# Delta heads: eight small transfers of zeros clear M's diagonal blocks in place of GpSimd's masked copies

## The chip, the cores and the metric

The kernel runs as one program on one core of a Trainium2 chip. The metric is the device time of one execution in microseconds. The kernel before takes 2490.13 us, the median of three runs (2487.48 to 2493.46).

## What is computed

The reference is a two-layer decoder. Its first layer begins with a gated delta rule over 16 key heads, each with two value heads; the change is inside it. For each chunk of tokens the reference solves with a unit lower triangular matrix:

```python
decay = jnp.where(tri, jnp.exp(jnp.where(tri, diff, 0.0)), 0.0)
M = jnp.where(tri_s, jnp.einsum('bhnci,bhndi->bhncd', k_b, k) * decay, 0.0)
Tinv = jax.scipy.linalg.solve_triangular(eye + M, jnp.broadcast_to(eye, M.shape), lower=True)
u = Tinv @ v_b
w = Tinv @ (k_b * jnp.exp(g)[..., None])
...
def step(S, inp):
    u_i, w_i, a_i, qg_i, kd_i, gl_i = inp
    v_new = u_i - w_i @ S
    o_i = qg_i @ S + a_i @ v_new
    S = S * jnp.exp(gl_i)[..., None, None] + jnp.einsum('bhck,bhcv->bhkv', kd_i, v_new)
    return (S, o_i)
```

The batch is 4, the sequence 256 and the width 256. After this layer come a context mixing, a routed feed-forward, a latent attention, a cross attention and a dequantised MLP; the change does not touch them.

## The kernel before, in words

`delta_heads` runs 16 steps, one for each key head, as five instruction streams written out by hand (one each for SP, TensorE, ScalarE, VectorE and GpSimd). The streams meet only in semaphores. Each stream does a first part, two steps written out, a loop over pairs of steps, and two last steps written out; a step is `body(s, more, prev)`, where `nxt` is the next head, whose projections, convolutions and norms are done within the current step, and `prev` the head before, whose output is finished there. Chunks are 128 tokens here, so a head has two chunks and two value heads: four groups g, each of 128 partitions by 4 batches x 128 columns.

The steps around the change, for one head:

- TensorE forms the products of the keys with each other (KK) and of queries and keys (KQ). VectorE masks them (L1002, L1006), ScalarE takes exponentials of the decays into E, and VectorE builds M from E and the masked products, 16 instructions (L1017), one semaphore count `m_ready` for each group. GpSimd builds `at` from E (L1138) and the scaled output of the head before (L1127, in the tile shown as L2T), then makes C, a copy of M in which the eight 16 x 16 blocks on the diagonal are zero (L1143, mask `off_blocks`, one instruction for each group).
- The diagonal blocks are inverted by substitution. SP waits for all of M, stores the eight blocks to the scratch tensor scr_d in DRAM (L545, eight transfers of 16 KB), waits for them, and loads them back as prob (L547), one small problem to a partition. VectorE, after scaling the values (L1026) and the convolution for the next head's keys (L877 to L881), does the 15 rows of the substitution (L1036, L1038): row i multiplies an i x i piece, so the instructions have 1, 4, 9, ... 225 elements. SP waits for the last one, stores inv to scr_t (L549), waits, and loads its blocks into the diagonal of TdT (L552, eight transfers). The rest of TdT was set to zero once.
- TensorE meanwhile does the next head's projections (L585), the output of the head before (L619, L631) and the z projection (L609). Then it waits for `t_loaded` and `c_ready` and multiplies C with TdT (L640), which opens the block-wise solve; ScalarE empties each result.
- GpSimd next squares the next head's keys and queries (L1104). The squares have no buffers of their own: they are written into M, which is free once M has been stored and copied. So GpSimd waits for `d_stored` and `c_ready` first, and for the SiLU on ScalarE that makes the keys. TensorE sums the squares by a product with ones (L593), from which the norms come.

The queue of SP is one stream: whatever it waits for holds up all transfers behind it. Within a step its order is g_row, the eight stores, prob, the store of inv, the eight loads, then the weights of the next heads.

Of the kernel before, what the change touches and what calls it, by code (L numbers as in the profile page):

```python
# [18 lines left out]
P = 128  # L19
# [134 lines left out]
def constants(nc, K):  # L154

    with ExitStack() as ctx:
        t = Tools(nc, ctx, "c_")
        made, loaded = t.sem("made"), t.sem("loaded")
        block = ctx.enter_context(nc.Block())

        @block.sync
        def _(sp):
            for c in range(NC):
                sp.dma_start(K["xs"][:, c * B:(c + 1) * B, :],
                             K["x_dram"].rearrange("b (c p) d -> c p b d", p=P)[c]).then_inc(loaded, 16)
            sp.wait_ge(loaded, 16 * NC)

        @block.gpsimd
        def _(pool):
            n = 0  # L170
            for name in ("ident", "ones", "upper", "strict_lower", "off_blocks"):
                pool.memset(K[name][:, :], 0.0 if name == "ident" else 1.0).then_inc(made, 1)
                n += 1
            pool.memset(K["minus_half"][:, :], -0.5).then_inc(made, 1)
            pool.wait_ge(made, n + 1)

            pool.affine_select(out=K["ident"][:, :], in_=K["ident"][:, :], compare_op=ALU.not_equal, fill=1.0,
                               base=0, pattern=[[-1, P]], channel_multiplier=1)

            pool.affine_select(out=K["upper"][:, :], in_=K["upper"][:, :], compare_op=ALU.is_ge, fill=0.0,  # L180
                               base=0, pattern=[[1, P]], channel_multiplier=-1)

            pool.affine_select(out=K["strict_lower"][:, :], in_=K["strict_lower"][:, :], compare_op=ALU.is_gt,
                               fill=0.0, base=0, pattern=[[-1, P]], channel_multiplier=1)

            v = K["off_blocks"][:, :].rearrange("p (b j) -> p b j", j=16)
            pool.affine_select(out=v, in_=v, compare_op=ALU.is_ge, fill=0.0, base=-16,
                               pattern=[[-16, P // 16], [0, 16]], channel_multiplier=1).then_inc(made, 1)
            pool.wait_ge(made, n + 2)


# [60 lines left out]
SUB = 16  # L252
# [120 lines left out]
def delta_heads(nc, K):  # L373
# [34 lines left out]
    with ExitStack() as ctx:  # L408
# [28 lines left out]
        E = [t.sb(f"E{g}", [P, B * P]) for g in range(NG)]  # L437
        M_all = t.sb("M", [P, NG, B * P])
        M = [M_all[:, g, :] for g in range(NG)]
        C = [t.sb(f"C{g}", [P, B * P]) for g in range(NG)]  # L440
        KX = [t.sb(f"KX{j}", [P, B * P]) for j in range(4)]
        at = [t.sb(f"at{g}", [P, B * P]) for g in range(NG)]
        prob = t.sb("prob", [P, SUB, SUB])
# [10 lines left out]
        KKm, KQm, X, Y = KX[0:2], KX[2:4], KX[0:2], KX[2:4]  # L454
        usil, ufac, oS, S = nLT, L2T, nL, carried
        first_order = ogT[0:VR]
        sq = [M[0:2], M[2:4]]
        to_sub = K["scr_d"]
        from_sub = K["scr_t"]

# [4 lines left out]
        y_read = [t.sem(f"y_read{a}") for a in range(VR)]  # L465
        (setup, w_loaded, wz_loaded, f_mul, wo_loaded, conv_done, silu_done, sq_done, rn_ready, sc_ready,
         g_loaded, e_raw, e_abs,
         e_ready, m_ready, at_ready, c_ready, d_stored, d_loaded, sub_done, t_stored, t_loaded,
         u_ready, u_sq, f_part, f_pow, f_ready, uf_ready, dve_sem, taps_in, dve_first, x_ready) = (
            t.sem(s) for s in (  # L470
                "setup", "w_loaded", "wz_loaded", "f_mul", "wo_loaded", "conv_done", "silu_done", "sq_done",
                "rn_ready",
                "sc_ready", "g_loaded", "e_raw", "e_abs", "e_ready", "m_ready", "at_ready", "c_ready", "d_stored",
                "d_loaded", "sub_done", "t_stored", "t_loaded", "u_ready", "u_sq", "f_part", "f_pow",
                "f_ready", "uf_ready", "dve", "taps_in", "dve_first", "x_ready"))
        W_out = K["W_out"].rearrange("(h r p) n -> p h r n", r=VR, p=P)
# [1 line left out]
        unit = lambda a, b: a[:, b * P:(b + 1) * P]  # L478
        block_of = lambda a, k: a[:, :, :].rearrange("p g (b t) -> p (g b) t", b=B)[
            SUB * k:SUB * (k + 1), :, SUB * k:SUB * (k + 1)]  # L480
        tokens4 = lambda a, c, b: a[:, b * T + c * P:b * T + (c + 1) * P]
        over = lambda mask: broadcast(mask[:, :], 1, B)
        col4 = lambda v, c: broadcast(v[:, c * B:(c + 1) * B], 2, P)
# [27 lines left out]
        def _(sp):  # L511
# [25 lines left out]
            def body(s, more, prev):  # L537
                h = s.pair * 2 + s.parity
                if more:
                    sp.wait_ge(e_raw, s.count(NG, NG))  # L540
                    load_g_rows(h + 1)

                sp.wait_ge(m_ready, s.count(NG, NG))
                for k in range(NSUB):
                    sp.dma_start(to_sub[:, k].rearrange("u i j -> i u j"), block_of(M_all, k)).then_inc(d_stored, 16)  # L545
                sp.wait_ge(d_stored, s.count(16 * NSUB, 16 * NSUB))
                sp.dma_start(prob[:, :, :], to_sub.rearrange("u k i j -> (u k) i j")).then_inc(d_loaded, 16)  # L547
                sp.wait_ge(sub_done, s.count(1, 1))
                sp.dma_start(from_sub.rearrange("u k i j -> (u k) i j"), inv[:, :, :]).then_inc(t_stored, 16)  # L549
                sp.wait_ge(t_stored, s.count(16, 16))  # L550
                for k in range(NSUB):
                    sp.dma_start(block_of(TdT_all, k), from_sub[:, k].rearrange("u i j -> i u j")  # L552
                                 ).then_inc(t_loaded, 16)

                front.wait_full(sp, s, z_fill(more, 3))
                sp.dma_start(w_out[:, :, :], W_out[:, h, :, :]).then_inc(wo_loaded, 16)
                if more:
                    load_late(h + 1)
                    if not (isinstance(h, int) and h + 2 >= HK):
                        load_w(h + 2)  # L560
# [2 lines left out]
            sp.wait_ge(t_loaded, 16 * NSUB * HK)  # L563
            sp.wait_ge(d_stored, 16 * NSUB * HK)
            sp.wait_ge(t_stored, 16 * HK)

        @block.tensor
        def _(pe):
# [105 lines left out]
            def body(s, more, prev):  # L674
# [21 lines left out]
                fill_z(s, more)  # L696

                pe.wait_ge(t_loaded, s.count(16 * NSUB, 16 * NSUB))
                pe.wait_ge(c_ready, s.count(NG, NG))
                for pair in range(2):  # L700
                    gs = (2 * pair, 2 * pair + 1)
                    for g in gs:
                        four(s, names["LT", g], lambda b: unit(C[g], b), lambda b: unit(TdT[g], b))
                        four(s, names["L", g], lambda b: unit(TdT[g], b), lambda b: unit(C[g], b))
                    for g in gs:
                        work.wait_emptied(pe, s, names["LT", g])
                        work.wait_emptied(pe, s, names["L", g])
                        four(s, names["L2T", g], lambda b: unit(nL[g % 2], b), lambda b: unit(nLT[g], b))
# [389 lines left out]
        def _(pool):  # L1098
# [31 lines left out]
            def body(s, more, prev):  # L1130
# [7 lines left out]
                    pool.tensor_tensor(at[g][:, :], E[g][:, :], KQm[c][:, :], ALU.mult).then_inc(at_ready, 1)  # L1138
                if prev:
                    output_factor(prev, 1)  # L1140
                for g in range(NG):
                    pool.wait_ge(m_ready, s.count(NG, g + 1))
                    pool.tensor_tensor(tile4(C[g]), tile4(M[g]), over(K["off_blocks"]), ALU.mult).then_inc(c_ready, 1)  # L1143
                if more:
                    pool.wait_ge(d_stored, s.count(16 * NSUB, 16 * NSUB))
                    pool.wait_ge(c_ready, s.count(NG, NG))
                    square(nxt, 0)
                    square(nxt, 1)
                    norm_pow(nxt)
# [1383 lines left out]
def program(nc, dram, out, stages=range(6)):  # L2533
    K = dict(dram)
    with ExitStack() as ctx:
        keep = Tools(nc, ctx, "k_")
        K["xs"] = keep.sb("xs", [P, NT, DIM])
        K["xnT"] = keep.sb("xnT", [P, KC, TOK])
        for name in ("ident", "ones", "upper", "strict_lower", "off_blocks"):
            K[name] = keep.sb(name, [P, P])  # L2540
        K["minus_half"] = keep.sb("minus_half", [P, 2 * NT])
        K["scr_d"] = nc.dram_tensor("scr_d", (NC * VR * B, NSUB, SUB, SUB), F32, kind="Internal").ap()
# [78 lines left out]
```

## Time and profile before

| | |
|---|---|
| median of three runs | 2490.13 us |
| profiled execution | 2491.58 us |
| its span | 2489.5 us |
| TensorE busy | 2218.8 us (89%) |
| VectorE busy | 1577.8 us (63%) |
| ScalarE busy | 1299.9 us (52%) |
| GpSimd busy | 650.7 us (26%) |
| copies into C, L1143 | 64, 93.1 us in all |
| waits of SP for the substitution, L549 | 259.3 us in 16 |

The delta heads take the span from some 35 us to some 1460 us. The 16 steps are alike but for the first (nothing is left from a head before) and the last (no head follows). Busy shares are averages over stages of different kinds, so what an edit is worth has to be read from the wait that ends last at its place. In the rows, PE is TensorE, PEld its weight loads, DVE VectorE, ACT ScalarE, POOL GpSimd and SPq the queue of SP; d_ stands before the names of this stage.

### The profile page before, as it was taken

The page shows a single profiled execution, that of the slowest core. Times are in us where ns is not written, and L with a number is a line of the kernel's source. Part 1 is how long each engine was busy: PE and PEld are TensorE (multiplying, and loading weights), DVE is VectorE, ACT ScalarE, POOL GpSimd, SP SyncE. Part 2 cuts the span into 40 slices and gives each one's busy share as a digit, 9 for nine tenths or more (in the row PEclk, how much of TensorE's full clock was granted, in tenths as well). Part 3 has the DMA queues.
Part 4 walks back from the last instruction along what each step waited for, and adds up shares of the span by engine and source line. Part 5 has one row for each costly group of instructions (what it writes and reads, how often), then busy time and mean ns, then how long its engine had stood idle before and what let it go on. Part 6 is the DMA issues. An engine that isn't in the chain of part 4 may idle for free. (4 is left out here: it accounts for less than half of the span.)

```text
span 2489.5 us, 40380 instructions
## 1 busy us (share of the span) xinstructions
PE 2218.8 (89%) x14004; PEld 1858.6 (75%) x14004; DVE 1577.8 (63%) x2819; ACT 1299.9 (52%) x3145; POOL 650.7 (26%) x393
## 2 busy tenths in 40 slices
PE   5699999999999999999999874999789987999977
PEld 3588778777877877887788764888656663999966
DVE  5756866786696678668667426555456666555543
ACT  4365565566556656655665442333245553666642
POOL 0333432444243234424333311000034432000010
PEclk9799999999999999999999886999999998999989
DMA  2111101211110121011010001111010000000010
GB/s 90 53 33 56 43 24 55 60 40 27 56 48 20 54 60 44 22 56 45 24 54 18 14 11 31 50 50 40 18 26 25 25 13 30 0 0 0 0 38 17
DMA packets 144868, 85.42 MB, mean 34 GB/s; under 512 B 85492, under 2 KB 123382, under 8 KB 144696
## 3 DMA queue, kind: packets, MB, share of 16 engines
q1 hardware_dynamic: 144696, 83.23, 11.8%
q8 instruction: 95, 1.56, 0.3%
q14 instruction: 77, 0.63, 0.1%
HBM read 77.82 MB, written 5.37 MB: 33 GB/s over the span
## 5 line engine op out<-in xcount | busy, mean ns | idle before, releaser
L753 ACT ACTIVATE d_padded<-d_f 64x256 f32<-64x256 f32 x512 | 193.8, 379 | 233.6 <-PE d_f L585 222.8
L786 ACT ACTIVATE d_KX<-d_y 128x512 f32<-128x512 f32 x256 | 152.8, 597 | 145.1 <-PE d_y L647 145.1
L1120 POOL TENSOR_TENSOR d_fb<-d_fb,k_minus_half 128x8 f32<-128x8 f32 x32 | 53.7, 1677 | 522.4 <-DVE d_fb L979 522.4
L2181 ACT ACTIVATE y_e<-y_s,y_nmax 128x256 f32<-128x256 f32 x256 | 119.0, 469 | 101.8 <-DVE y_nmax L2255 101.8
L2255 DVE TENSOR_REDUCE y_nmax<-y_s 128x2 f32<-128x512 f32 x128 | 88.6, 692 | 108.8 <-PE y_s L1185 108.8
L609 PE MATMUL d_f<-a_w_z,k_xnT 128*128 128x256 f32 x512 | 121.0, 391 | 17.3 <-ACT d_z L766 12.8
L2101 PEld LDWEIGHTS y_o<-y_v,y_pT 128*128 128x128 f32 x1024 | 125.5, 193 | 13.8 <-issue 12.7
L609 PEld LDWEIGHTS d_f<-a_w_z,k_xnT 128*128 128x128 f32 x512 | 96.7, 193 | 47.9 <-ACT d_z L766 18.4
L2101 PE MATMUL y_o<-y_v,y_pT 128*128 (+1 forms) x1024 | 129.7, 253 | 1.4 <-ACT y_pT L2192 1.3
L1138 POOL TENSOR_TENSOR d_at<-d_E,d_KX 128x512 f32<-128x512 f32 x64 | 121.6, 1929 | 4.9 <-DVE d_KX L1006 4.9
L1036 DVE TENSOR_TENSOR d_prod<-d_inv,d_prob 128x1 f32<-128x1 f32 (+14 forms) x240 | 113.3, 472 | 11.2 <-DMA d_prob<-scr_d 3.5
L631 PE MATMUL d_w<-d_w_out,d_ogT 128*128 128x256 f32 x512 | 117.1, 388 | 0.6
L585 PE MATMUL d_f<-a_w_v,d_quarters 128*128 128x512 f32 x256 | 116.9, 600 | 0.0
L1057 DVE TENSOR_TENSOR d_nLT<-d_w,d_z 128x512 f32<-128x512 f32 x32 | 22.1, 692 | 146.3 <-PE d_w L640 145.9
L631 PEld LDWEIGHTS d_w<-d_w_out,d_ogT 128*128 128x128 f32 x512 | 98.4, 195 | 16.0 <-issue 2.7
L1079 DVE TENSOR_TENSOR d_nLT<-d_w,d_nL 128x512 f32<-128x512 f32 x32 | 22.0, 688 | 129.4 <-PE d_w L640 129.4
L1104 POOL TENSOR_TENSOR d_M<-d_kT 128x512 f32<-128x512 f32 x32 | 49.4, 1561 | 193.4 <-ACT d_kT L761 193.4
L1127 POOL TENSOR_TENSOR d_L2T<-d_nLT,d_fo 128x512 f32<-128x512 f32 x64 | 92.6, 1467 | 5.8 <-DVE d_fo L984 5.8
L1143 POOL TENSOR_TENSOR d_C<-d_M,k_off_blocks 128x512 f32<-128x512 f32 x64 | 93.1, 1482 | 2.5 <-DVE d_M L1017 2.5
L879 DVE SCALAR_TENSOR_TENSOR d_vT<-d_padded,d_tap,d_vT 128x1024 f32<-128x1024 f32 x64 | 92.1, 1440 | 2.3
L1183 PE MATMUL y_s<-y_khl,y_qm 128*128 128x256 f32 x256 | 83.3, 325 | 10.8 <-DVE y_s L1167 10.8
L585 PEld LDWEIGHTS d_f<-a_w_v,d_quarters 128*128 128x128 f32 x256 | 45.7, 189 | 61.7 <-issue 37.3
(423 smaller groups left out, 6291.4 us busy)
## 6 DMA issues: line engine op xcount, KB each, us to landing
d_g_row<-g_rows SPq DMA_DIRECT2D x32, 512.0 KB, 4.6
a_w_k<-W_qkvz SPq DMA_DIRECT2D x16, 512.0 KB, 5.0
a_w_q<-W_qkvz SPq DMA_DIRECT2D x16, 512.0 KB, 5.9
a_w_v<-W_qkvz SPq DMA_DIRECT2D x16, 512.0 KB, 6.8
a_w_z<-W_qkvz SPq DMA_DIRECT2D x16, 256.0 KB, 3.5
d_w_out<-W_out SPq DMA_DIRECT2D x16, 256.0 KB, 2.8
f_w<-W1T SPq DMA_DIRECT2D x22, 128.0 KB, 2.2
f_w<-W3T SPq DMA_DIRECT2D x22, 128.0 KB, 2.3
```

Source lines behind the costliest of these rows:

```text
L585: last = pe.matmul(bank[:, :], own, w_in[min(j, 2)][:, k, :], start=(k == 0), stop=(k == KC - 1))
L609: last = pe.matmul(front.bank(s, f)[:, i * 256:(i + 1) * 256], xnT[:, k, columns(2 * j + i)], w_in[3][:, k, :], start=(k == 0), stop=(k == ...
L631: last = pe.matmul(work.bank(s, base + YO + j)[:, i * 256:(i + 1) * 256], unit(ogT[2 * c + a], b), w_out[:, a, :], start=(a == 0), stop=(a ...
L753: last = act.activation(padded[j % NCB][64 * half:64 * (half + 1), 2 * (f % 2) + i, TAPS - 1:], front.bank(s, f)[64 * i:64 * (i + 1), half ...
L786: act.activation(out[:, :], ybank[a][:, :], ACT.Copy).then_inc(y_read[a], 1)
L879: link(dve.scalar_tensor_tensor(out=y, in0=src[:, :, k:k + T], scalar=w[:, j, k:k + 1], in1=y, op0=ALU.mult, op1=ALU.add))
L1036: ch.link(dve.tensor_tensor(prod[:, 0:i, 0:i], inv[:, 0:i, 0:i], broadcast(prob[:, i, 0:i], 1, i), ALU.mult))
L1127: pool.tensor_tensor(tile4(ufac[g]), tile4(usil[g]), col4(fo[:, g % 2, :], g // 2), ALU.mult).then_inc(uf_ready, 1)
L1138: pool.tensor_tensor(at[g][:, :], E[g][:, :], KQm[c][:, :], ALU.mult).then_inc(at_ready, 1)
L1143: pool.tensor_tensor(tile4(C[g]), tile4(M[g]), over(K["off_blocks"]), ALU.mult).then_inc(c_ready, 1)
L2101: last = pe.matmul(mixed.bank(s, 0)[:, m * XHD:(m + 1) * XHD], pT[b][:, (2 * ck + c) * P:(2 * ck + c + 1) * P], v[:, ck * B + b, bass.ds(h ...
L2181: last = act.activation(e[p][:, m, :], scored.bank(s, b)[:, c * T:(c + 1) * T], ACT.Exp, bias=nmax[p][:, 2 * b + c:2 * b + c + 1], accum_o ...
```

## The change

M's diagonal blocks are cleared in place by eight transfers of zeros, and TensorE reads M instead of C. C, its mask and the four copies of each head are gone; the squares get buffers of their own. The zeros come from a piece of TdT beside its diagonal. The clears are issued by SP once the blocks have been stored and the load of prob is issued; they need no wait on SP of their own. TensorE waits for `m_cleared` where it waited for `c_ready`.

```diff
@@ constants, gpsimd
-            for name in ("ident", "ones", "upper", "strict_lower", "off_blocks"):
+            for name in ("ident", "ones", "upper", "strict_lower"):
...
-            v = K["off_blocks"][:, :].rearrange("p (b j) -> p b j", j=16)
-            pool.affine_select(out=v, in_=v, compare_op=ALU.is_ge, fill=0.0, base=-16,
-                               pattern=[[-16, P // 16], [0, 16]], channel_multiplier=1).then_inc(made, 1)
...
@@ delta_heads
-        C = [t.sb(f"C{g}", [P, B * P]) for g in range(NG)]
+        squared = [t.sb(f"squared{g}", [P, B * P]) for g in range(NG)]
...
-        sq = [M[0:2], M[2:4]]
+        sq = [squared[0:2], squared[2:4]]
...
+        zero_block = TdT_all[:, :, :].rearrange("p g (b t) -> p (g b) t", b=B)[0:SUB, :, SUB:2 * SUB]
...
@@ sync, body
                 sp.dma_start(prob[:, :, :], to_sub.rearrange("u k i j -> (u k) i j")).then_inc(d_loaded, 16)
+                for k in range(NSUB):
+                    sp.dma_start(block_of(M_all, k), zero_block).then_inc(m_cleared, 16)
                 sp.wait_ge(sub_done, s.count(1, 1))
...
@@ tensor, body
                 pe.wait_ge(t_loaded, s.count(16 * NSUB, 16 * NSUB))
-                pe.wait_ge(c_ready, s.count(NG, NG))
+                pe.wait_ge(m_cleared, s.count(16 * NSUB, 16 * NSUB))
...
-                        four(s, names["LT", g], lambda b: unit(C[g], b), lambda b: unit(TdT[g], b))
-                        four(s, names["L", g], lambda b: unit(TdT[g], b), lambda b: unit(C[g], b))
+                        four(s, names["LT", g], lambda b: unit(M[g], b), lambda b: unit(TdT[g], b))
+                        four(s, names["L", g], lambda b: unit(TdT[g], b), lambda b: unit(M[g], b))
...
@@ gpsimd, body
-                for g in range(NG):
-                    pool.wait_ge(m_ready, s.count(NG, g + 1))
-                    pool.tensor_tensor(tile4(C[g]), tile4(M[g]), over(K["off_blocks"]), ALU.mult).then_inc(c_ready, 1)
                 if more:
-                    pool.wait_ge(d_stored, s.count(16 * NSUB, 16 * NSUB))
-                    pool.wait_ge(c_ready, s.count(NG, NG))
                     square(nxt, 0)
```

In the two streams that change, one step inside the loop reads as follows. GpSimd before, from the scaled output of the head before (L2T) to the squares of the next head, which stand in M (line numbers of the kernel before):

```order
L1138 TENSOR_TENSOR d_at<-d_E,d_KX 128x512 [waits d_e_ready]
L1127 TENSOR_TENSOR d_L2T<-d_nLT,d_fo 128x512 [waits d_f_ready]
L1127 TENSOR_TENSOR d_L2T<-d_nLT,d_fo 128x512
L1143 TENSOR_TENSOR d_C<-d_M,k_off_blocks 128x512 [waits d_m_ready] x4
L1145 ISA
L1101 REGISTER_ALU [waits d_c_ready,d_d_stored]
L1104 TENSOR_TENSOR d_M<-d_kT 128x512 [waits d_silu_done]
```

The same place on GpSimd in the change:

```order
L1138 TENSOR_TENSOR d_at<-d_E,d_KX 128x512 [waits d_e_ready]
L1127 TENSOR_TENSOR d_L2T<-d_nLT,d_fo 128x512 [waits d_f_ready]
L1127 TENSOR_TENSOR d_L2T<-d_nLT,d_fo 128x512
L1101 REGISTER_ALU
L1104 TENSOR_TENSOR d_squared<-d_kT 128x512 [waits d_silu_done]
```

The copies stood behind the scaled output and ahead of the squares, and nothing comes in their place; the squares wait for the SiLU alone. On SP the step before has, from the stores of M's blocks (scr_d) to the loads of TdT:

```order
L545 DMA scr_d<-d_M 16x16x16 x7
L546 ISA
L547 DMA d_prob<-scr_d 128x256 [waits d_d_stored]
L549 DMA scr_t<-d_inv 128x256 [waits d_sub_done]
L550 ISA
L552 DMA d_TdT<-scr_t 16x16x16 [waits d_t_stored]
L552 DMA d_TdT<-scr_t 16x16x16 x7
```

And in the change, where the line numbers are three lower behind the deleted ones:

```order
L542 DMA scr_d<-d_M 16x16x16 x7
L543 ISA
L544 DMA d_prob<-scr_d 128x256 [waits d_d_stored]
L546 DMA d_M<-d_TdT 16x16x16 x8
L548 DMA scr_t<-d_inv 128x256 [waits d_sub_done]
L549 ISA
L551 DMA d_TdT<-scr_t 16x16x16 [waits d_t_stored]
L551 DMA d_TdT<-scr_t 16x16x16 x7
```

The eight clears (d_M<-d_TdT) stand between the load of prob and the wait for the substitution, in front of the store of inv.

## Rows read from the trace of the kernel before

**Rows 1.** Waits of TensorE, 60 to 1460 us: total us, times, longest.
```profile
PE d_w L640 <- DMA d_TdT<-scr_t: 15.3, 16, 5.1
```

**Rows 2.** Timeline of TensorE, the inner head's longest wait: start, us, [idle before <-releaser].
```profile
466.88 1.15 PE L640 MATMUL d_w<-d_TdT,d_C 128*128 128x128 f32 x8 [0.81 <-DMA d_TdT<-scr_t]
```

**Rows 3.** Timeline of SP's queue, one inner step.
```profile
528.19 0.34 SPq L547 DMA_DIRECT2D d_prob<-scr_d  x1
545.32 0.34 SPq L549 DMA_DIRECT2D scr_t<-d_inv  x1
547.04 3.77 SPq L552 DMA_DIRECT2D d_TdT<-scr_t  x8
```

**Rows 4.** Timeline of the engines, the same inner step.
```profile
532.39 5.93 POOL L1143 TENSOR_TENSOR d_C<-d_M,k_off_blocks 128x512 f32<-128x512 f32 x4
...
533.44 1.22 DVE L1036 TENSOR_TENSOR d_prod<-d_inv,d_prob 128x1 f32<-128x1 f32 x1
...
534.88 1.01 DVE L1036 TENSOR_TENSOR d_prod<-d_inv,d_prob 128x4 f32<-128x4 f32 x1
...
538.59 0.19 DVE L1036 TENSOR_TENSOR d_prod<-d_inv,d_prob 128x25 f32<-128x25 f32 x1
...
548.39 3.72 PE L609 MATMUL d_f<-a_w_z,k_xnT 128*128 128x256 f32 x16 [0.91 <-ACT d_z L766]
...
552.52 1.16 PE L640 MATMUL d_w<-d_TdT,d_C 128*128 128x128 f32 x8 [0.41 <-DMA d_TdT<-scr_t]
...
556.19 2.03 PE L640 MATMUL d_w<-d_nLT,d_nL 128*128 128x128 f32 x16
```

**Rows 5.** Timeline, the first head; the last row is M in an inner one.
```profile
85.44 10.99 DVE L1017 SCALAR_TENSOR_TENSOR d_M<-d_E,d_s,d_KX 128x128 f32<-128x128 f32 x16
...
90.33 1.30 POOL L1143 TENSOR_TENSOR d_C<-d_M,k_off_blocks 128x512 f32<-128x512 f32 x1 [0.23 <-DVE d_M L1017]
...
96.51 1.27 POOL L1143 TENSOR_TENSOR d_C<-d_M,k_off_blocks 128x512 f32<-128x512 f32 x1 [0.75 <-DVE d_M L1017]
...
104.60 0.18 DVE L1036 TENSOR_TENSOR d_prod<-d_inv,d_prob 128x16 f32<-128x16 f32 x1
...
120.11 2.07 PE L640 MATMUL d_w<-d_TdT,d_C 128*128 128x128 f32 x8 [5.13 <-DMA d_TdT<-scr_t]
...
518.85 4.29 DVE L1017 SCALAR_TENSOR_TENSOR d_M<-d_E,d_s,d_KX 128x128 f32<-128x128 f32 x16
```

**Rows 6.** Timeline, the last head.
```profile
1397.09 4.94 POOL L1143 TENSOR_TENSOR d_C<-d_M,k_off_blocks 128x512 f32<-128x512 f32 x4
1397.38 1.00 DVE L1036 TENSOR_TENSOR d_prod<-d_inv,d_prob 128x1 f32<-128x1 f32 x1 [3.51 <-DMA d_prob<-scr_d]
...
1416.46 1.16 PE L640 MATMUL d_w<-d_TdT,d_C 128*128 128x128 f32 x8 [3.04 <-DMA d_TdT<-scr_t]
...
1421.76 2.02 PE L640 MATMUL d_w<-d_nLT,d_nL 128*128 128x128 f32 x16
```

**Rows 7.** Windows, last head: length, PE, PEld, DVE, ACT, POOL busy, PEclk, DMA, GB/s.
```profile
1413.40:1416.40 3.00, 0.02 (x1) 0.00 (x0) 0.00 (x0) 0.60 (x1) 0.00 (x0) 1.00 0.34 50
1416.40:1421.70 5.30, 5.24 (x32) 5.24 (x33) 0.00 (x0) 1.79 (x3) 0.00 (x0) 0.68 0.11 37
```

**Rows 8.** Windows from one head's first product with TdT to the next's.
```profile
815.09:900.71 85.62, 81.10 (x532) 68.57 (x532) 61.94 (x116) 51.66 (x117) 32.44 (x19) 0.98 0.16 44
900.71:988.19 87.48, 81.18 (x532) 68.61 (x533) 62.30 (x116) 52.11 (x117) 31.68 (x19) 0.98 0.16 44
988.19:1075.46 87.27, 82.73 (x532) 70.21 (x533) 62.11 (x116) 51.54 (x116) 32.59 (x19) 0.96 0.15 43
1075.46:1163.60 88.14, 82.39 (x532) 70.27 (x533) 62.50 (x116) 51.96 (x117) 32.61 (x19) 0.96 0.16 44
```

**Rows 9.** DMA issues: engine, count, KB each, median us to landing.
```profile
d_prob<-scr_d SPq DMA_DIRECT2D x16, 128.0 KB, 2.0
d_TdT<-scr_t SPq DMA_DIRECT2D x128, 16.0 KB, 2.1
```

More of the change, by code:

```diff
@@ L183, in _ @@
             pool.affine_select(out=K["strict_lower"][:, :], in_=K["strict_lower"][:, :], compare_op=ALU.is_gt,
-                               fill=0.0, base=0, pattern=[[-1, P]], channel_multiplier=1)
-            v = K["off_blocks"][:, :].rearrange("p (b j) -> p b j", j=16)
-            pool.affine_select(out=v, in_=v, compare_op=ALU.is_ge, fill=0.0, base=-16,
-                               pattern=[[-16, P // 16], [0, 16]], channel_multiplier=1).then_inc(made, 1)
+                               fill=0.0, base=0, pattern=[[-1, P]], channel_multiplier=1).then_inc(made, 1)
             pool.wait_ge(made, n + 2)
@@ L467, in delta_heads @@
          g_loaded, e_raw, e_abs,
-         e_ready, m_ready, at_ready, c_ready, d_stored, d_loaded, sub_done, t_stored, t_loaded,
+         e_ready, m_ready, at_ready, m_cleared, d_stored, d_loaded, sub_done, t_stored, t_loaded,
          u_ready, u_sq, f_part, f_pow, f_ready, uf_ready, dve_sem, taps_in, dve_first, x_ready) = (
@@ L472, in delta_heads @@
                 "rn_ready",
-                "sc_ready", "g_loaded", "e_raw", "e_abs", "e_ready", "m_ready", "at_ready", "c_ready", "d_stored",
+                "sc_ready", "g_loaded", "e_raw", "e_abs", "e_ready", "m_ready", "at_ready", "m_cleared", "d_stored",
                 "d_loaded", "sub_done", "t_stored", "t_loaded", "u_ready", "u_sq", "f_part", "f_pow",
@@ L565, in _ @@
             sp.wait_ge(t_stored, 16 * HK)
+            sp.wait_ge(m_cleared, 16 * NSUB * HK)
         @block.tensor
@@ L2538, in program @@
         K["xnT"] = keep.sb("xnT", [P, KC, TOK])
-        for name in ("ident", "ones", "upper", "strict_lower", "off_blocks"):
+        for name in ("ident", "ones", "upper", "strict_lower"):
             K[name] = keep.sb(name, [P, P])
```

## The prediction

> **What bounds the kernel now.** I read, in this order: the page's engine shares, the list of waits restricted to the sixteen head steps, the timeline of one inner step with the queue of SP in it, then the first and the last step, and last the windows that show the granted clock of each step.
>
> The change sits in the delta heads, the first 1450 us or so. TensorE is busy nearly throughout there, so an edit is worth only what TensorE waits for. The list of waits shows one wait that the edited code can reach: the matmul at L640 that opens the products with TdT waits for the transfer that brings TdT back, 15.3 us in 16 waits, the longest 5.1 [rows 1]. In the table of waits that is one wait for each head. The first head has 5.13 us of it [rows 5], the last 3.04 [rows 6], so the fourteen inner heads share 15.3 - 5.13 - 3.04 = 7.1 us, up to 0.81 each [rows 2].
>
> What sets the moment at which TdT lands? In an inner step the load of prob leaves SP at 528.19 and SP then stands still until the substitution on VectorE ends, 545.32 [rows 3]; from there to the first product it is 545.32 to 552.52, 7.2 us of store, wait and eight loads, which the change leaves alone. TensorE has by then finished the z matmuls: 548.39 + 3.72 = 552.11, and waits the 0.41 us to 552.52 [rows 4]. So the end of the substitution decides by a few tenths, and VectorE reached it late: prob had landed 2.0 us after its issue [rows 9], at 530.2, but the first row began at 533.44 [rows 4].
>
> The substitution itself is slowed. GpSimd's four masked copies run from 532.39 for 5.93 us; in that stretch the multiplications on 1, 4, 9 and 16 elements take 1.22, 1.01 and twice the like of it (1.00 us each), and right behind it the larger one on 25 elements takes 0.19 [rows 4]. In the first head, where no copy runs beside the rows, the one on 16 elements takes 0.18 [rows 5]. Four rows thus lose 1.22 + 1.01 + 1.00 + 1.00 - 4 x 0.17 = 3.55 us to the copies in each inner step.
>
> **The change part by part.**
>
> *The copies go (64, four a head).* GpSimd itself is waited for by nobody at that place: its next work, the squares, waits for a SiLU on ScalarE, so nothing of the 5.93 us is gained directly. What is gained is VectorE's 3.55 us. Inner step: the substitution ends at 545.32 - 3.55 = 541.8, TdT is there 7.2 us later at 549.0, and TensorE needs it at 552.11. The wait falls away whole with 3.1 us to spare; what is late next is TensorE's own z work, which ScalarE's gates hold (0.91 us of idle before the last group [rows 4]), and that doesn't move. So the gain is the wait, not the 3.55 us: 7.1 us over fourteen steps. All that follows in a step is started by TensorE's products, so the tenths are kept and not given back.
>
> *The first head.* Here the copies lie beside the building of M: sixteen products take 10.99 us against 4.29 in an inner step, and the copies, each of which starts when its quarter of M is done, start at 90.33 to 96.51, three quarters in 6.18 us, 2.06 each, where 4.29 / 4 = 1.07 is the undisturbed one [rows 5]. Without the copies those three quarters take 3 x 0.99 = 3.0 us less. M is stored, reloaded and solved that much earlier; the 5.13 us wait stays, since TdT and the z work both move with VectorE. I count 2.9. (The first quarter is slowed by the products for `at`, which stay.)
>
> *The last head.* VectorE has no convolution there and starts its rows as soon as prob lands; the first of them takes 1.00 us beside the copies [rows 6]. Four rows x 0.83 = 3.3 us earlier is more than the wait of 3.04, so the wait goes. Behind it TensorE runs at a granted clock of 0.68 over 5.30 us, that is partly at 1.2 instead of 2.4 GHz, where it had 1.00 while it idled before [rows 7]. The four groups of products that take 556.19 - 552.52 = 3.67 us in an inner step [rows 4] take 1421.76 - 1416.46 = 5.30 here [rows 6]. The idle time is the only thing that sets the two places apart, so I count the 1.63 as gained with it; bounds 0 and 1.63. Sum for this head 3.04 + 1.63 = 4.7.
>
> *Eight clears on SP's queue.* They stand behind the load of prob and ahead of the store of the inverse. The trace has no transfer from SBUF to SBUF. The nearest row is the load of TdT, of the same shape and also 64-byte pieces written to SBUF: eight issues in 3.77 us [rows 3], 2.1 us to landing [rows 9]. So the clears are issued from 528.5 to 532.3 and landed by 534.4. SP would otherwise wait for the substitution until 541.8, and TensorE asks for cleared blocks at 552.1: the cover is 9 us on the queue and 17 us for TensorE. Cost counted: 0. Below nothing is excluded, for nothing is shortened by a transfer that is added. The upper bound is that the load of prob is held up by all of them, 3.77 + 2.1 - 0.47 = 5.4 us: in the inner steps 3.2 us before VectorE comes and 3.1 at TensorE hide that, in the first head 5.4 is late and in the last 5.4 - 0.3, together +10.5. I take 0, since they are issued after prob.
>
> *The rest at nothing.* The squares get buffers of their own and lose the wait for M's stores: they wait for the SiLU, which comes later. TensorE reads M in the form in which it read C. One memset and one select less at the start: GpSimd is done there while x is still being loaded. One more wait on SP at the end of the layer: long met.
>
> **The sum.** 7.1 + 2.9 + 4.7 = 14.7 us. The profiled execution took 2491.58 us (span 2489.5); less 14.7 it is 2476.9. It lay 1.45 above the median of the runs shown, 2490.13, so the forecast in terms of that median is 2475.4.
>
> **Rivals.**
>
> *The clock eats it.* Inner steps come at a mean granted clock of 0.98 or 0.96. One kind of step takes 85.62 at 0.98 and 87.27 at 0.96, the other (with the loop's branch in it) 87.48 and 88.14 [rows 8]: 1.65 and 0.66 us. Five of the fourteen windows between the first products of head 0 and head 14 are at 0.96. Which step gets the longer spell at 1.2 GHz may change when each is shortened by some tenths. If all were at 0.96 that costs six times 1.65 and three times 0.66, some 12 us: 2487. If none, some 5 us are gained: 2470. For it: the pattern is irregular already. Against: the work in front of each spell (the columns of ones for the norms) stays as it is, so the mix should too.
>
> *The rows are slow for another reason.* If the first four rows were slow by themselves, and the last gap before TdT were TensorE's own, nothing would move: 2490. Against it stand the rows of the first head, 0.18 us for the same shape, and that exactly four rows are slow beside exactly four copies.
>
> *Slower: the clears clog the rings.* The inverse's store and the loads of TdT follow the clears. If a clear took far longer than a load of TdT, they would hold up the very path that decides. The point: the clears must still be running at 541.8 + 3.1 = 544.9, 16.4 us after their start, three times the 5.4 above. At three and a half times (18.9 us) each inner step would start 2.5 us after its z work instead of 0.5: 14 x 2.0 = 28 us, 2518 from these alone. For it: all eight read the same sixteen partitions, and nothing in the trace does so. Against it: eight stores and eight loads of this size keep up with SP's issue.
> The Trainium skill (DMA: Bandwidth & Descriptors, Specifications) speaks for this rival: it says that below 512 bytes a transfer is done as a read, a change and a write. No run here shows that step apart; the load of TdT writes the same 64-byte pieces, and its 2.1 us hold whatever it costs, so by the row the sum stays as it is.
>
> **Chances.** The forecast 0.73, the clock 0.13, other reason 0.07, clogged rings 0.07. About 0.2% (5 us) is what a measurement of this kernel can tell from no change. Faster by more: the forecast and a third of the clock's cases, 0.77; within: the rest of these and the second rival, 0.16; slower: 0.07. The range runs from the good end of the clock with the 2.6 us by which the fastest run shown lies under the median, 2468, to the clock's bad end and the bound of a late prob (2475.4 + 10.5 = 2486), 2487.
>
> **What the profile after would show.** Right: the first four rows of the substitution at 0.2 us in every inner head; SP's wait for the substitution shorter by 3.5 us, less the 3.8 of issue in it; no wait of TensorE for TdT in heads 1 to 15, and still some 5 us in head 0; M in the first head built in some 8 us; L640 at full clock after the last head's z. Wrong: a wait at L640 put down to the clears; a clear that needs over 5 us to land; prob landing later than 2.0 us after its issue; or the same waits as now in spite of short rows.

## The result, and the profile after

The changed kernel takes 2463.76 us, the median of five runs (2459.39 to 2473.54), against 2490.76 for the kernel before in the same rounds (2487.48 to 2493.46): ratio 0.9897, 95% interval 0.9874 to 0.9921, 27.0 us faster. The forecast was 2475.4, faster by 14.7; the time lies 4.2 us below the range of 2468 to 2487. Direction and mechanism held; the sizes of the waits and of the clock's share did not. The profiled execution took 2459.39 us, its span is 2457.7.

The list of TensorE's waits in the delta heads after (total us, times, longest) has one wait where [rows 1] had sixteen; it is the first head's:

```profile
PE d_w L640 <- DMA d_TdT<-scr_t: 7.7, 1, 7.7
```

The inner step after, against [rows 3, 4], in the queue of SP (start, us): the clears (L546) lie between prob and the wait for the substitution.

```profile
516.62 0.34 SPq L544 DMA_DIRECT2D d_prob<-scr_d  x1
517.00 5.18 SPq L546 DMA_DIRECT2D d_M<-d_TdT  x8
530.15 0.36 SPq L548 DMA_DIRECT2D scr_t<-d_inv  x1
531.89 3.76 SPq L551 DMA_DIRECT2D d_TdT<-scr_t  x8
```

The same step on VectorE and TensorE:

```profile
521.85 0.15 DVE L1036 TENSOR_TENSOR d_prod<-d_inv,d_prob 128x1 f32<-128x1 f32 x1
...
523.01 0.17 DVE L1036 TENSOR_TENSOR d_prod<-d_inv,d_prob 128x16 f32<-128x16 f32 x1
...
536.82 3.72 PE L609 MATMUL d_f<-a_w_z,k_xnT 128*128 128x256 f32 x16 [0.91 <-ACT d_z L766]
540.38 1.05 PE L640 MATMUL d_w<-d_TdT,d_M 128*128 128x128 f32 x8
...
543.95 2.03 PE L640 MATMUL d_w<-d_nLT,d_nL 128*128 128x128 f32 x16
```

The four slow rows are gone (0.15 to 0.17 us now), and the first product follows the z matmuls without an idle stretch. From the start of the last z group to that product it is 540.38 - 536.82 = 3.56 us, where it was 552.52 - 548.39 = 4.13 [rows 4]: 0.57 less, though the wait shown before was 0.41.

The first head (against [rows 5]) and the last (against [rows 6]), in the timeline:

```profile
81.32 7.96 DVE L1017 SCALAR_TENSOR_TENSOR d_M<-d_E,d_s,d_KX 128x128 f32<-128x128 f32 x16
...
112.90 1.44 PE L640 MATMUL d_w<-d_TdT,d_M 128*128 128x128 f32 x5 [7.73 <-DMA d_TdT<-scr_t]
...
1387.94 1.05 PE L640 MATMUL d_w<-d_TdT,d_M 128*128 128x128 f32 x8
...
1391.51 2.03 PE L640 MATMUL d_w<-d_nLT,d_nL 128*128 128x128 f32 x16
```

M takes 10.99 - 7.96 = 3.03 us less in the first head. The last head's first four groups take 1391.51 - 1387.94 = 3.57 us where they took 5.30.

The windows from one first product to the next, heads 8 to 11, against [rows 8] (length; busy us of PE, PEld, DVE, ACT, POOL; granted clock; DMA share; GB/s):

```profile
797.68:882.68 85.00, 80.87 (x534) 68.67 (x532) 57.58 (x116) 51.80 (x116) 25.65 (x15) 0.98 0.18 46
882.68:970.21 87.53, 82.13 (x534) 70.36 (x533) 57.68 (x116) 51.92 (x116) 25.44 (x15) 0.96 0.18 45
970.21:1053.63 83.42, 79.29 (x533) 67.10 (x532) 57.28 (x116) 51.82 (x116) 25.35 (x15) 1.00 0.19 47
1053.63:1141.13 87.50, 82.15 (x534) 70.36 (x532) 57.66 (x116) 51.92 (x116) 25.45 (x15) 0.96 0.18 45
```

A short step at a clock of 0.98 takes 85.00 instead of 85.62, and some heads now run at 1.00 throughout, which no inner head did before.

**What the clock does in a head.** Behind the sixteen products with one column of ones (L593; the profile has two records for each) TensorE often runs for a few us at 1.2 GHz, called a spell here. In the timeline after, head 9 has such a spell and head 10 none:

```profile
893.55 3.63 PE L593 MATMUL d_f<-k_ones,d_squared 128*128 128x1 f32 x32
897.04 3.26 PE L647 MATMUL d_y<-d_vpp,d_TdT 128*128 128x128 f32 x16
900.09 2.40 PE L640 MATMUL d_w<-d_KX,d_L2T 128*128 128x128 f32 x16
...
981.08 3.63 PE L593 MATMUL d_f<-k_ones,d_squared 128*128 128x1 f32 x32
984.57 2.03 PE L647 MATMUL d_y<-d_vpp,d_TdT 128*128 128x128 f32 x16
986.44 2.01 PE L640 MATMUL d_w<-d_KX,d_L2T 128*128 128x128 f32 x16
```

The groups behind take 3.26 and 2.40 us instead of 2.03 and 2.01, some 1.6 in all. In windows from 10 to 24 us behind the first product this reads as a granted clock of 0.88 and 1.00:

```profile
892.68:906.68 14.00, 14.00 (x111) 14.00 (x111) 5.13 (x9) 6.78 (x11) 2.90 (x1) 0.88 0.24 76
980.21:994.21 14.00, 13.77 (x121) 13.58 (x120) 5.15 (x9) 7.71 (x13) 2.90 (x1) 1.00 0.25 76
```

Before, two heads had a spell of twice the length; its window in head 10:

```profile
998.19:1012.19 14.00, 14.00 (x97) 14.00 (x96) 6.86 (x10) 5.71 (x9) 3.54 (x2) 0.76 0.20 76
```

Over heads 1 to 13 this window reads 0.88 eleven times and 0.76 twice before, and 0.88 nine times and 1.00 four times after. The clock's whole share I take from the fifteen windows between the sixteen first products: length times (1 - granted clock), summed. This "lost clock" is 39.6 us before and 33.0 after. Both are of one execution, and with the clock read to 0.01 each sum is uncertain by about 1 us.

All timed runs together give a steadier figure, since each has its span and its mean granted clock on record: span x (1 - clock), which takes in the later layers and idle stretches too. It averages 126.9 us in the 67 runs of the kernel before that stand beside the experiments, and 118.2 in ten runs of the change (five of them from experiment 7): 8.7 less, give or take 4. Span x clock, what is left, falls from 2359.0 to 2344.0, by 15.0, give or take 5.

### The profile page after: what moved, and what is told of

Read it like the earlier page. It is cut to its first block and busy times, and to the rows that moved or that the text cites. A ratio compares the mean times of both kernels' runs of the same rounds, so it can differ in the third digit from the quotient of the medians.

```text
span 2457.7 us, 40416 instructions
## 1 busy us (share of the span) xinstructions
PE 2198.1 (89%) x14004; PEld 1845.5 (75%) x14004; DVE 1505.2 (61%) x2819; ACT 1301.3 (53%) x3145; POOL 544.7 (22%) x327
## 5 line engine op out<-in xcount | busy, mean ns | idle before, releaser
L609 PE MATMUL d_f<-a_w_z,k_xnT 128*128 128x256 f32 x512 | 118.4, 385 | 14.4 <-ACT d_z L766 12.8
L1138 POOL TENSOR_TENSOR d_at<-d_E,d_KX 128x512 f32<-128x512 f32 x64 | 121.7, 1929 | 4.9 <-DVE d_KX L1006 4.9
L1104 POOL TENSOR_TENSOR d_squared<-d_kT 128x512 f32<-128x512 f32 x32 | 51.5, 1629 | 277.0 <-ACT d_kT L761 277.0
L585 PEld LDWEIGHTS d_f<-a_w_v,d_quarters 128*128 128x128 f32 x256 | 45.7, 189 | 61.7 <-issue 37.3
L805 ACT ACTIVATE d_junk<-d_nLT 128x128 f32<-128x128 f32 x256 | 79.0, 308 | 13.9 <-DVE d_nLT L1082 5.2
L640 PE MATMUL d_w<-d_KX,d_at 128*128 128x128 f32 x512 | 64.7, 280 | 23.5 <-issue 23.5
```

Source lines behind the costliest of these rows:

```text
L585: last = pe.matmul(bank[:, :], own, w_in[min(j, 2)][:, k, :], start=(k == 0), stop=(k == KC - 1))
L609: last = pe.matmul(front.bank(s, f)[:, i * 256:(i + 1) * 256], xnT[:, k, columns(2 * j + i)], w_in[3][:, k, :], start=(k == 0), stop=(k == ...
```

## Experiments

Each kernel was timed against the kernel before in five rounds; the medians of before were 2487.55 to 2488.26 in them. "Ratio" is to that.

**1. Put the copies back, beside the rows.** The changed kernel, and in GpSimd's step:

```diff
+                for g in range(NG):
+                    pool.wait_ge(m_ready, s.count(NG, g + 1))
+                    pool.wait_ge(at_ready, s.count(NG, g + 1))
+                    pool.tensor_tensor(tile4(unused[g]), tile4(at[g]), over(K["upper"]), ALU.mult).then_inc(copied, 1)
+                pool.wait_ge(copied, s.count(NG, NG))
```

> The change, with four GpSimd instructions of the old form put back at the old place in each head; they read at and write a tile that nobody reads. Theory A (what the change gives is VectorE's lost time, and with it the wait for TdT; the rest of the 27 us is the clock, whose spells at 1.2 GHz fall as they happen to): the first four rows are at 1.0 us again, the wait for TdT is back in each inner head, and the time rises by the part that hangs on the copies, 10.8 us for the inner heads + 3.0 for M in the first head + 3.3 in the last, some 17, to about 2480. Theory B (the missing spells are a consequence of the missing waits): everything returns, about 2490. Theory C (the copies were never what slowed the rows): stays at 2464.

Measured: 2489.75 us, ratio 1.0010 [0.9998, 1.0022]. All 26 us are back. The squares keep their own buffers in this kernel, so these are not where the gain is. M in the first head, the copies and the rows in its timeline:

```profile
85.42 10.98 DVE L1019 SCALAR_TENSOR_TENSOR d_M<-d_E,d_s,d_KX 128x128 f32<-128x128 f32 x16
...
533.22 5.92 POOL L1146 TENSOR_TENSOR d_unused<-d_at,k_upper 128x512 f32<-128x512 f32 x4
...
534.26 1.22 DVE L1038 TENSOR_TENSOR d_prod<-d_inv,d_prob 128x1 f32<-128x1 f32 x1
535.52 0.15 DVE L1040 TENSOR_REDUCE d_inv<-d_prod 128x1 f32<-128x1 f32 x1
535.70 1.00 DVE L1038 TENSOR_TENSOR d_prod<-d_inv,d_prob 128x4 f32<-128x4 f32 x1
```

And its list of waits:

```profile
PE d_w L642 <- DMA d_TdT<-scr_t: 16.3, 16, 5.2
```

The tile read and the mask are others than before, and the price is the same. It doesn't yet tell the rows from the copies' mere presence.

**2. The same copies, behind the substitution.** One line more than in 1:

```diff
+                pool.wait_ge(sub_done, s.count(1, 1))
                 for g in range(NG):
```

> The changed kernel with the four GpSimd copies of each head put back (into a tile nobody reads), but started only when the substitution on VectorE has ended. Theory, that the copies cost only what they take from the rows beside them: rows at 0.15 to 0.18 us, TensorE waits for TdT in the first head alone (about 7.7), time as of the change, 2464 (ratio 0.990), at most 3 us more where the squares come a little later. Rival, that the copies cost by their mere presence (GpSimd's work, or the clock): 2475 to 2490.

Measured: 2468.65 us, ratio 0.9929 [0.9915, 0.9943], 5 us above the change; rows at 0.15 to 0.17, M in the first head back at 7.95, and TensorE waits for TdT in head 0 alone (6.7). So 21 of the 26 us hang on the place of the copies, beside the rows and, in the first head, beside the making of M. A part of the rest is a new wait: the squares start behind the copies, and TensorE now waits for them in four more heads, 1.0 us in all (the longest, 12.8, is there in the change too):

```profile
PE d_f L595 <- POOL d_squared L1106: 13.7, 5, 12.8
```

The lost clock is 38.4 in this profile against 33.0, but over all runs it averages 121.7, which is not clear of the change's 118.2. What the rest is stays open. The copies do slow what is beside them now: VectorE's convolution for the queries takes 4.38 instead of 2.61 us.

```profile
533.54 6.38 POOL L1147 TENSOR_TENSOR d_unused<-d_at,k_upper 128x512 f32<-128x512 f32 x4 [9.36 <-DVE d_inv L1040]
...
536.62 4.38 DVE L881 SCALAR_TENSOR_TENSOR d_qT<-d_padded,d_tap,d_qT 128x1024 f32<-128x1024 f32 x2
```

**3. The change without its clears.** SP's loop at L545 and both waits on `m_cleared` are out; M keeps its diagonal blocks, so the solve computes with other numbers.

```diff
-                for k in range(NSUB):
-                    sp.dma_start(block_of(M_all, k), zero_block).then_inc(m_cleared, 16)
...
-                pe.wait_ge(m_cleared, s.count(16 * NSUB, 16 * NSUB))
+                pe.wait_ge(m_ready, s.count(NG, NG))
```

> The change without the eight clears and without the wait for them; M keeps its diagonal blocks, so the products with TdT are taken with those in. The clears cost nothing by theory A: 2464, within 4 us either way for the clock. If the clears do cost something (a later prob in the first or last head, or a wait of TensorE), it is up to 10 us faster, 2454.

Measured: 2466.21 us, ratio 0.9913 [0.9896, 0.9930]. The same waits as the change (7.7 in head 0). It is 2.5 us above the change, not below: no cost of the clears shows where they stand.

**4. The clears ahead of prob.**

```diff
-                sp.dma_start(prob[:, :, :], to_sub.rearrange("u k i j -> (u k) i j")).then_inc(d_loaded, 16)
                 for k in range(NSUB):
                     sp.dma_start(block_of(M_all, k), zero_block).then_inc(m_cleared, 16)
+                sp.dma_start(prob[:, :, :], to_sub.rearrange("u k i j -> (u k) i j")).then_inc(d_loaded, 16)
```

> The change with the eight clears issued ahead of the load of prob. Their issue is 3.8 us, so prob lands 3.8 us later. Inner heads: VectorE waits about 1 us for it and has 3.1 to spare, nothing; first head +3.8, last head +3.4. Together about +7, 2471. If the rings were clogged by the clears (the rival), 5 us and more beyond that in each head.

Measured: 2489.47 us, ratio 1.0005 [0.9993, 1.0017]: 26 us above the change, far more than expected. Its SP queue and DMA issues (KB each, median us to landing):

```profile
529.74 5.17 SPq L545 DMA_DIRECT2D d_M<-d_TdT  x8
534.96 0.60 SPq L546 DMA_DIRECT2D d_prob<-scr_d  x1
...
d_prob<-scr_d SPq DMA_DIRECT2D x16, 128.0 KB, 2.6
```

And the waits that it makes:

```profile
DVE d_prod L1036 <- DMA d_prob<-scr_d: 57.3, 16, 9.8
...
PE d_w L640 <- DMA d_TdT<-scr_t: 23.6, 9, 13.0
```

Prob is issued 5.2 us later, since the eight issues take that long, and lands in 2.6 instead of 2.0. TdT's waits grow by 23.6 - 7.7 = 15.9 (5.3 in the first head, 5.8 in the last, and 4.8 in seven inner heads, for which nothing was expected), lost clock by 40.7 - 33.0 = 7.7. The place behind prob, one line in the code, is worth the whole gain.

**5. Hold VectorE up without GpSimd.** Four, then seven memsets ahead of the rows:

```diff
+                for i in range(4):
+                    dve.memset(unused[:, :], 0.0).then_inc(idled, 1)
+                    dve.wait_ge(idled, s.count(4, i + 1))
                 dve.wait_ge(d_loaded, s.count(16, 16))
```

> The change with four memsets of 128x512 on VectorE ahead of each head's substitution, some 2.2 us. Theory A: inner heads have 3.1 us to spare behind the substitution, so nothing there; the first head has none, +2.2; the last hides it in its wait for prob. Together 2466. If any lateness of VectorE costs, 16 x 2.2 = 35 us, 2499.

> The changed kernel, no copies, with seven memsets of 128x512 on VectorE ahead of the rows, some 7 x 0.55 = 3.85 us, a little more than the copies took from them (3.55). If the lateness of the rows is all that the copies did: waits for TdT back at 0.5 to 1.1 us in the inner heads and 3.5 to 4 in the last; 3.85 for the first head, 14 x 0.77 = 10.8 and 3.3 for the others, 18 in all: 2482, and 2485 to 2488 if the share of the granted clock comes back too, the last head's 1.7 among it. Rival, that it needs GpSimd's copies themselves: waits return but the time stays under 2475.

Measured: 2471.81 us for four, ratio 0.9927 [0.9910, 0.9944], and 2516.32 for seven, 1.0115 [1.0099, 1.0131]. A memset and its wait take 0.66 us, not the 0.55 that I had counted, so the rows start 2.6 and 4.6 us late:

```profile
539.75 0.48 DVE L1037 MEMSET d_unused<- 128x512 f32 x1
540.41 0.48 DVE L1037 MEMSET d_unused<- 128x512 f32 x1 [0.17 <-DVE d_unused L1037]
```

The waits of the two:

```profile
PE d_w L642 <- DMA d_TdT<-scr_t: 11.3, 2, 10.5
```

```profile
PE d_w L642 <- DMA d_TdT<-scr_t: 38.5, 15, 12.6
```

At 2.6 us no inner head waits, as the cover of 3.1 us in the prediction has it; at 4.6 all fourteen do, 1.5 to 2.2 us each. So the waits need no copies. With seven, 34 us of the 52.6 above the change are waits (4.9 in head 0, 25.9 + 14 x 0.26 in the others; the last head has none, as its memsets lie under its wait for prob), and 49.2 - 33.0 = 16.2 are lost clock. My number (2482 to 2488) is out: the memsets took 0.75 us a head more than counted, and the clock 16.2 us where I had 3 to 6. The rival (under 2475) is out too. With four, expected 2466, the trace has 10.48 - 7.73 = 2.75 in head 0 and 0.78 + 0.26 in the last. The last head's wait is not the memsets': its rows still wait 2.5 us for prob behind them, and in this execution the eight stores of M took 5.09 us to issue, not 3.77. Lost clock is 36.6 - 33.0 = 3.6 more in this profile but averages 116.1 over all runs, so some 5 of the 8.0 us above the change stay unexplained.

**6. Hold TdT up and nothing else.** SP stores inv three times:

```diff
+                for i in range(3):
-                sp.dma_start(from_sub.rearrange("u k i j -> (u k) i j"), inv[:, :, :]).then_inc(t_stored, 16)
-                sp.wait_ge(t_stored, s.count(16, 16))
+                    sp.dma_start(from_sub.rearrange("u k i j -> (u k) i j"), inv[:, :, :]).then_inc(t_stored, 16)
+                    sp.wait_ge(t_stored, s.count(48, 16 * (i + 1)))
```

> The changed kernel, no copies, VectorE untouched; SP stores inv three times, each behind the last, so that TdT lands two round trips later: 2 x 1.74 = 3.48 us, about what the copies took (3.55). Theory, that a later TdT is all the direct price: waits back at 0.3 to 0.8 in the inner heads, 11.2 in the first and 3 in the last; 3.5 + 10.6 + 3.2 + 1.7 for the last head's clock = 19: 2483 if the granted clock behind the sums of squares stays as in the change, 2488 to 2491 if its share comes back with the waits. Rival, that the time comes from VectorE or GpSimd being free: under 2475.

Measured: 2486.10 us, ratio 0.9986 [0.9977, 0.9995], with the waits

```profile
PE d_w L641 <- DMA d_TdT<-scr_t: 18.6, 16, 11.1
```

VectorE and GpSimd are as free as in the change, and 22.3 of the 27 us are gone again. So the direct part of the gain comes by way of TdT's arrival. By the trace: 3.4 more wait in head 0, 5.1 + 14 x 0.26 = 8.7 in the inner heads, 2.7 in the last, and 39.6 - 33.0 = 6.6 of lost clock, 21.4 in all. The last head's wait is 2.44 here and its products keep the full clock, where waits of 3.04 and 3.31 (before and experiment 1) were followed by 0.67 over 5.2 us; that is 1.7 of the 4.7 us by which this kernel stays under the full 27.

**7. How steady is the clock's share?** The changed kernel once more, and with an idle stretch for TensorE elsewhere (a copy of 512 columns on ScalarE ahead of the last copy of the first solve):

```diff
+                        if c == 0 and e == 3 and a == 1:
+                            act.activation(unused[:, :], xnT[:, 0, 0:B * P], ACT.Copy).then_inc(idled, 1)
+                            act.wait_ge(idled, s.count(1, 1))
```

> The change itself once more, to have it beside the others on one chip and to see its clock in a second profile. Theory A (the granted clock's spells fall by chance of phase): the same 2464 within some 7 us, but the heads without a spell at 1.2 GHz are others than 2, 5, 10 and 12, and their number differs. If the missing spells belong to the change, it is about the same number again, and the mean clock of its runs stays above that of the kernel before.

> The change with one extra ScalarE copy of 512 columns in each head, put ahead of the last copy of the first solve, some 15 us behind the products that sum the squares; TensorE waits for that copy, about 0.7 us a head, so a head is as long again as before the change. The added wait alone: 16 x 0.7 = 11 us, 2475. If the clock's part of the gain hangs on the length of a head, it goes too, and the time is 2481 or more. If it hangs on the wait ahead of the squares' products, it stays, 2475.

Measured: 2463.53 us, ratio 0.9894 [0.9876, 0.9911], and 2468.49, 0.9919 [0.9903, 0.9935]. The change repeats to 0.2 us, with mostly other heads free of spells (3, 5, 11 and 13; before 2, 5, 10 and 12) and a lost clock of 35.6 in its profile. The idle stretch came out at 0.25 us a step only (85.24 for 85.00) where 0.7 was meant, too little to stand for the waits: on its question this one is inconclusive. Lost clock was 34.8.

**8. Change the products in front of the spells.** Wide sums of squares, in the kernel before, in the change, and in the change with the copies of experiment 1:

```diff
-                            last = pe.matmul(bank[:, j * NT + m:j * NT + m + 1],
+                            last = pe.matmul(bank[:, WIDE * (j * NT + m):WIDE * (j * NT + m + 1)],
...
-                                             K["ones"][:, 0:1], start=True, stop=True)
+                                             K["ones"][:, 0:WIDE], start=True, stop=True)
```

with WIDE = 32, and VectorE reading every 32nd column.

> The kernel before, with the sixteen products that sum the squares made 32 columns wide in place of one (the other 31 columns are not read). The traces show a spell at 1.2 GHz behind these products in nearly every head, which costs 1.65 to 1.7 us. If the spell comes from the one-column products, it goes in all heads: 15 spells and two double ones, some 28 us, 2462. If it comes from something else, the time stays at 2490; if 32 columns take longer than one, it is above.

> The same widening in the change. Here 11 heads have the spell, so 11 x 1.7 = 18 us less than 2464, about 2446. By theory A the distance to the widened kernel before is then what the copies alone cost, some 17 us with no clock in it; by theory B, in which the clock's part is a consequence of the waits, the distance stays 27.

> The changed kernel with the copies put back beside the rows, and with sums-of-squares products of 32 columns. Theory, that the copies bring back the waits for TdT and that the rest of their price sits in the clock behind the one-column products: 2475, as the kernel before with the wide products (2474.8, ratio 0.9955), so 18 to 19 us above the change with them (2456.3). Rival, that the copies cost 26 us whatever the clock does there: 2482.

Measured: 2474.77 us, ratio 0.9956 [0.9941, 0.9971]; 2456.27, 0.9881 [0.9860, 0.9901]; 2471.95, 0.9947 [0.9928, 0.9966]. The spells vanish in some heads and not in all, so the gain is 13 us in the kernel before and 7.5 in the change, where 28 and 18 were expected. The change with wide products is the fastest version here. From wide to wide the change is worth 2474.77 - 2456.27 = 18.5, where 27 was expected if the clock's part came with the waits whatever the sums, and taking the copies back costs 15.7, where 18 to 19 were expected and 26 by the rival: about the direct terms (18.7, below).

The runs say why. Lost to the clock over the whole execution, in us, by the average of the runs (each average uncertain by 1 to 3):

| | narrow sums | wide sums |
|---|---|---|
| before, waits for TdT in each head | 126.9 | 111.4 |
| change with copies (experiment 1), waits in each head | 127.3 | 114.4 |
| TdT late (6), waits in each head | 125.3 | |
| clears first (4), waits in nine heads | 131.7 | |
| seven memsets (5), waits in all heads but the last | 136.4 | |
| change, no inner waits | 118.2 | 111.0 |
| no clears (3), no inner waits | 118.7 | |
| copies later (2), no inner waits | 121.7 | |
| four memsets (5), no inner waits | 116.1 | |
| idle stretch (7), no inner waits for TdT | 123.3 | |

With one-column sums, the kernels that wait for TdT in the inner heads lose 125 to 136 us and the others 116 to 123; with sums of 32 columns the waits make no clear difference. So the clock's part of the gain went with the waits, and only where thin products follow.

## Why the prediction was right, and where it was wrong

*The rows, the waits, the way.* Right, and shown: rows at 0.15 to 0.18 us; no wait for TdT but in head 0; the copies act through the rows (1, 2) and the rows through TdT's arrival (5, 6). SP's wait for the substitution, before and after:

```profile
SPq L549 <- DVE d_inv L1038: 259.3, 16, 16.8
...
SPq L548 <- DVE d_inv L1038: 115.6, 16, 8.0
```

It fell by 9.0 a head: the 3.55 of the rows, and the rest the clears' issue (5.2 in an inner step). The rivals "rows slow for another reason" and "clogged rings" are out.

*The step that failed: "So the gain is the wait, not the 3.55 us: 7.1 us over fourteen steps".* The wait was read off the list as shown, and each is worth more. The z products' modelled ends overlap the next group, 536.82 + 3.72 = 540.54 against a start of 540.38, so 0.16 us of waiting lay hidden behind a busy engine; and the first group behind a wait ran 0.10 longer: four groups take 3.57 instead of 3.67. Per head that is 0.57 + 0.10 = 0.67 where 0.41 was shown, 0.26 more. The steps at a like clock agree: 85.62 to 85.00 is 0.62, with shown waits from 0.36 to 0.41 at the end of such steps. Fourteen heads make 7.1 + 14 x 0.26 = 10.7, a size taken from one head. The whole bears it out: from head 0's first product to head 15's it is 1416.46 - 120.11 = 1296.35 us before and 1387.94 - 112.90 = 1275.04 after, 21.3 less; without the 6.6 of lost clock that is 14.7, and 10.7 with the 3.3 of the last head (next) is 14.0.

*The other direct terms.* First head: 2.9 forecast, 10.99 - 7.96 = 3.03 measured. Its wait became 7.73, not 5: counted from M's first instruction, TdT was there 3.1 us earlier and TensorE's z work done 5.7 earlier, so the two did not move together as the prediction has it. Last head: 4.7 forecast, 81.69 - 78.38 = 3.3 for the step in front of its first product (1334.77 to 1416.46, and 1309.56 to 1387.94) and 5.30 - 3.57 = 1.7 for the clock behind. The direct sum is 10.7 + 3.0 + 3.3 + 1.7 = 18.7, 4.0 above the 14.7 on record.

*The clears.* Cost 0: right (3), and so is prob's landing at 2.0 us. The issue was mis-sized: 5.2 us for eight in an inner step and 6.2 to 6.3 in the first and last, where I took 3.77 from the loads of TdT. The landing of 2.1 us was as forecast:

```profile
d_prob<-scr_d SPq DMA_DIRECT2D x16, 128.0 KB, 2.0
d_M<-d_TdT SPq DMA_DIRECT2D x128, 16.0 KB, 2.1
```

The issue in the first and in the last head:

```profile
94.72 6.29 SPq L546 DMA_DIRECT2D d_M<-d_TdT  x8
...
1370.47 6.23 SPq L546 DMA_DIRECT2D d_M<-d_TdT  x8
```

The bound for a late prob, +10.5, was far too low (4): it had inner heads at nothing, where seven waited, and it held no clock; the waits alone grew by 15.9. Of the Trainium skill's read, change and write below 512 bytes (DMA: Bandwidth & Descriptors, Specifications) the landing shows no price beyond that of TdT's loads, 2.1 us for the same 64-byte pieces; no run here shows that step apart.

*The clock.* It stood as a rival to either side, with the mix taken to stay in the forecast. Its good end came, on top of a larger sum: lost clock fell by 6.6 us between the profiled executions, 4.0 with the repeat's profile. By the runs it is 8.7, with the 1.7 of the last head in it. 18.7 + 6.6 is 25.3 of the 27.0. The good end itself was short: it took 0.98 as the best clock of a step and counted 5 us, where three steps ran at 1.00. With the right direct terms the range's low end would have been 2464.0, 0.2 above the time: of the 4.2 us by which the time lies outside, 3.6 are the wait term.

*What stays open.* Why a wait for TdT is followed, behind the thin products some 11 us later, by more or longer spells, and which head has one, I can't derive. Single profiles don't settle it: 37.3 without the clears and 38.4 with the copies behind the rows, both free of inner waits, against 39.6 before; and 20.4 with wide sums and the copies back, the least of all, with waits in every head. Of the 32.2 us between the two profiled executions, 4.1 lie ahead of M's first instruction (85.44 and 81.32). That is no part of the change: the kernels of the experiments, with copies or without, start M between 80.6 and 85.4 in their profiles.

## What to carry to other kernels

The wait that the profile shows in front of a matmul under-read its worth here, 0.41 for 0.67 us: compare the distance from the last sure start ahead of it to the first start behind it, with and without the wait, and multiply that. Where one engine's side work slowed a chain of tiny instructions on another, moving it by a few us gave most of what removing it did (21 of 26 us), and the new transfers were free behind the one that is waited for and cost 26 us ahead of it. A term for the clock belongs into the sum with its sign open, not into a rival that excludes the forecast.

## What was not expected of the hardware

- Multiplications on 1 to 16 elements took 1.00 to 1.22 us on VectorE beside GpSimd's multiplications of 128x512, and 0.15 to 0.18 alone; the reductions between them took 0.15 to 0.17 in both cases. The Trainium skill (SBUF — State Buffer, Who interferes with whom) says that a VectorE instruction with two inputs in SBUF contends with a GpSimd instruction that reads SBUF, and that one with a single input doesn't unless it runs in a two-port mode. The rows agree: the multiplications have two inputs, the reductions one.
- The issue of eight transfers of zeros from SBUF to SBUF took 5.2 us, of eight loads of the same shape from DRAM 3.76.
- Behind TensorE's waits of about 2.2 us with seven memsets the granted clock over the next 4 us was 0.63 in one head and 1.00 in another, as the two windows show (heads 6 and 4):

```profile
651.22:655.22 4.00, 4.00 (x23) 4.00 (x24) 3.89 (x5) 1.20 (x2) 0.00 (x0) 0.63 0.90 285
...
473.03:477.03 4.00, 4.00 (x35) 4.00 (x36) 3.89 (x5) 1.92 (x4) 0.00 (x0) 1.00 0.90 289
```
